# Mean and variance of a second layer norm: two summing passes on ScalarE in place of VectorE's statistics instructions

**Profile.** How to read it: one execution, slowest core, us unless ns; L and a number is a source line. 1 busy time by engine, 2 the same in 40 slices (tenths; PEclk the granted TensorE clock), 3 DMA queues, 4 the chain that set the end, 5 groups by cost and what they waited for, 6 DMA issues and landing times. The chain is left out here.

```text
span 494.4 us, 12031 instructions
## 1 busy us (share of the span) xinstructions
PE 423.0 (86%) x2640; PEld 281.8 (57%) x2640; DVE 452.0 (91%) x3171; ACT 342.2 (69%) x557; POOL 282.1 (57%) x592
## 2 busy tenths in 40 slices
PE   0558999999999999999999999999999999995221
PEld 0338666656665667556665667656666666662100
DVE  5457889999999999999999999999999999999960
ACT  1654666877888778877888778777788779652440
POOL 3570323457656665667566665667656666556460
PEclk9969999999999999999999999999999999997855
DMA  8948704442244423453254423542245410000000
GB/s 276 330 177 300 275 23 162 161 160 83 89 172 172 132 66 143 170 161 97 81 170 170 136 72 132 170 170 95 85 160 170 161 41 20 14 11 12 11 11 21
DMA packets 20207, 62.53 MB, mean 126 GB/s; under 512 B 2209, under 2 KB 16596, under 8 KB 16596
## 3 DMA queue, kind: packets, MB, share of 16 engines
q1 hardware_dynamic: 20180, 62.24, 36.7%
HBM read 55.42 MB, written 3.41 MB: 119 GB/s over the span
## 5 line engine op out<-in xcount | busy, mean ns | idle before, releaser
L945 PE MATMUL agg_ps<-hi,mask 128*128 128x257 f16 x676 | 154.4, 275 | 9.4 <-DVE mask L659 9.4
L944 PE MATMUL agg_ps<-lo,mask 128*128 128x256 f16 x650 | 147.3, 275 | 3.0 <-DVE lo L682 2.9
L547 ACT ACTIVATE sim_sb<-sim_ps,wsim_scale 128x512 f32<-128x512 f32 x104 | 71.1, 684 | 56.6 <-PE sim_ps L986 53.9
L761 DVE MATCH_REPLACE8 rest<-s,sim_sb 128x128 f32<-128x128 f32 x416 | 110.0, 275 | 0.0
L756 DVE MAX8 s<-sim_sb 128x8 f32<-128x128 f32 x416 | 89.5, 277 | 0.8 <-ACT sim_sb L547 0.7
L986 PE MATMUL sim_ps<-wsim_hi,x2t_hi 128*128 128x512 f16 x208 | 80.2, 385 | 11.2 <-POOL x2t_lo L417 9.6
L766 DVE MAX8 s<-rest 128x8 f32<-128x128 f32 x416 | 89.5, 277 | 0.0
L986 PE MATMUL sim_ps<-wsim_lo,x2t_hi 128*128 128x512 f16 x208 | 79.8, 384 | 0.0
L986 PE MATMUL sim_ps<-wsim_hi,x2t_lo 128*128 128x512 f16 x208 | 79.6, 383 | 0.0
L945 PEld LDWEIGHTS agg_ps<-hi,mask 128*128 128x128 f16 x676 | 68.3, 101 | 18.2 <-issue 9.9
L944 PEld LDWEIGHTS agg_ps<-lo,mask 128*128 128x128 f16 x650 | 64.2, 99 | 11.3 <-issue 3.7
(11 more groups left out here) (115 smaller groups left out, 765.5 us busy)
## 6 DMA issues: line engine op xcount, KB each, us to landing
raw<-in_adj_t SPq DMA_DIRECT2D x26, 1664.0 KB, 7.1
xs_cur<-xs SPq DMA_DIRECT2D x26, 128.0 KB, 6.9
x_cur<-in_x SPq DMA_DIRECT2D x25, 128.0 KB, 6.6
out_x<-out_sb SPq DMA_DIRECT2D x25, 128.0 KB, 5.9
xs<-in_x SPq DMA_DIRECT2D x3, 768.0 KB, 6.3
x<-in_wq_t SPq DMA_DIRECT2D x1, 2048.0 KB, 13.4
x<-in_keys_t SPq DMA_DIRECT2D x1, 1024.0 KB, 16.9
xs<-in_x SPq DMA_DIRECT2D x1, 896.0 KB, 7.1
```

The lines of the kernel that those rows point to most:

```text
L547: act.activation(sim_sb[:, b, 4 * g:4 * g + 4], sim_ps[g % 2][:], ACT.Copy, scale=wsim_scale[:, 2:3]).then_inc(sim_ready, 1)
L761: done[k] = signal(dve.match_replace(rest[:, k], best[k][:, 0:8], sim_sb[:, b, q], TAKEN), sb_)
L944: pe.matmul(agg_ps[b][:, 0:D], mask[:, b, c], lo[:, c], start=False, stop=False)
L945: mm = pe.matmul(agg_ps[b][:, 0:D + 1], mask[:, b, c], hi[:, c, 0:D + 1], start=(c == 0), stop=(c == T - 1))
```

**Old kernel.**

| | before |
|---|---|
| median of 3 runs | 496.51 us (496.27 to 496.64) |
| span of the profiled execution | 494.4 us |
| PE (TensorE) busy | 423.0 us, 86% |
| DVE (VectorE) busy | 452.0 us, 91% |
| ACT (ScalarE) busy | 342.2 us, 69% |
| POOL (GpSimd) busy | 282.1 us, 57% |

**Computes.**

```python
def _layernorm(x, axis=-1, eps=1e-05):
    m = jnp.mean(x, axis=axis, keepdims=True)
    v = jnp.var(x, axis=axis, keepdims=True)
    return (x - m) / jnp.sqrt(v + eps)
...
        agg = mask @ x / jnp.maximum(deg, 1.0)
        self_f = x @ W_self + b_self
        nb_f = agg @ W_nb + b_nb
        combined = jnp.concatenate([self_f, nb_f], axis=-1)
        out = combined @ W_comb + b_comb
        return jax.nn.relu(out)
...
        sim = jnp.einsum('pbnhd,hkpd->pbnhk', q, keys)
        sx, ix = jax.lax.top_k(sim[0], TOPK)
        sy, iy = jax.lax.top_k(sim[1], TOPK)
        all_scores = (sx[..., :, None] + sy[..., None, :]).reshape(b, n, HEADS, TOPK * TOPK)
        scores, pk_idx = jax.lax.top_k(all_scores, TOPK)
...
    x = x + _L0_gnn_ref(_layernorm(x, axis=-1), adj, ...)
    x = x + _L0_ffn_ref(_layernorm(x, axis=-1)[None], ...)[0]
```

**Change tried.**

`stats` and `mean_and_variance` (one bn_stats and one bn_aggr per tile) leave VectorE. ScalarE gets `sum_of`, a pass that sums `x1`, and `squares_of`, a pass that sums squared differences from the mean; GpSimd forms the negative mean between them. In a step `sum_of` stands between the two halves of `mask_inv`, and `squares_of` behind the second.

```diff
+            def mean_of(t):
+
+                at_least(pool, x2_ready, t)
+                wait_apart(pool, sum_ready, t + 1, apart_pool)
+                pool.tensor_scalar(neg_mean[:], x1_sum[:], -1.0 / D, None, ALU.mult).then_inc(mean_ready, 1)
+
             def rstd_of(t):
 
-                at_least(pool, x2_ready, t)
-                wait_apart(pool, mv_ready, t + 1, apart_pool)
-                pool.tensor_scalar(veps[:], mvb[:, 1:2], EPS, UP ** -2, ALU.add, ALU.mult).then_inc(veps_step, 1)
+                wait_apart(pool, squares_ready, t + 1, apart_pool)
+                pool.tensor_scalar(veps[:], square_sum[:], UP ** -2 / D, EPS * UP ** -2, ALU.mult,
+                                   ALU.add).then_inc(veps_step, 1)
...
-                pool.tensor_scalar(shift[:], mvb[:, 0:1], rstd[:], -1.0, ALU.mult, ALU.mult).then_inc(rstd_ready, 1)
+                pool.tensor_tensor(shift[:], neg_mean[:], rstd[:], ALU.mult).then_inc(rstd_ready, 1)
...
                 if live(2):
                     residual(i + 2, b)
+                    mean_of(i + 2)
                 if live(-1) and live(0):
                     weigh(i - 1)
...
+            def sum_of(t):
+
+                wait_apart(act, x1_ready, t + 1, apart_act)
+                act.activation(junk[:], x1[:, bass.ds(t, 1), :].rearrange("p o d -> p (o d)"), ACT.Identity,
+                               accum_out=x1_sum[:]).then_inc(sum_ready, 1)
+
+            def squares_of(t):
+                wait_apart(act, mean_ready, t + 1, apart_act)
+                act.activation(junk[:], x1[:, bass.ds(t, 1), :].rearrange("p o d -> p (o d)"), ACT.Square,
+                               bias=neg_mean[:], accum_out=square_sum[:]).then_inc(squares_ready, 1)
...
                 if live(4):
                     mask_inv(i + 4, b, 0)
+                if live(2):
+                    sum_of(i + 2)
+                if live(4):
                     mask_inv(i + 4, b, 1)
+                if live(2):
+                    squares_of(i + 2)
                 if live(1):
                     keep_sim(i + 1, 1 - b, 3)
...
-            def stats(t):
-                wait_apart(dve, x1_ready, t + 1, apart_dve)
-                dve.bn_stats(st6b[:], x1[:, bass.ds(t, 1), :].rearrange("p o d -> p (o d)")).then_inc(st_step, 1)
-
-            def mean_and_variance(t):
-                wait_apart(dve, st_step, t + 1, apart_dve)
-                dve.bn_aggr(mvb[:], st6b[:]).then_inc(mv_ready, 1)
...
-                if live(2) and live(0):
-                    take(i, b, b, 0, lambda: stats(i + 2), lambda: mean_and_variance(i + 2))
-                elif live(0):
+                if live(0):
                     take(i, b, b, 0)
-                elif live(2):
-                    stats(i + 2)
-                    mean_and_variance(i + 2)
```

More of the change, by code:

```diff
@@ L117, in graph_and_experts @@
         r1 = sb("r1", [P, D])
-        st6b = sb("st6b", [P, 6])
-        mvb = sb("mvb", [P, 2])
+        junk = sb("junk", [P, D])
+        x1_sum = sb("x1_sum", [P, 1])
+        neg_mean = sb("neg_mean", [P, 1])
+        square_sum = sb("square_sum", [P, 1])
         veps = sb("veps", [P, 1])
@@ L189, in graph_and_experts @@
             sem("tp_done"), sem("lhs_ready"), sem("ob_done"), sem("r1_ready"), sem("x1_ready"))
-        st_step, mv_ready, veps_step, rstd_ready, x2_ready = (
-            sem("st_step"), sem("mv_ready"), sem("veps_step"), sem("rstd_ready"), sem("x2_ready"))
+        sum_ready, mean_ready, squares_ready, veps_step, rstd_ready, x2_ready = (
+            sem("sum_ready"), sem("mean_ready"), sem("squares_ready"), sem("veps_step"), sem("rstd_ready"),
+            sem("x2_ready"))
         x2hi_ready, x2lo_ready = sem("x2hi_ready"), sem("x2lo_ready")
@@ L465, in _ @@
             residual(0, 0)
+            mean_of(0)
             rstd_of(0)
@@ L636, in _ @@
             relu(0)
+            sum_of(0)
+            squares_of(0)
             for n in range(4, PH // 2):
@@ L888, in _ @@
             largest(4)
-            stats(0)
-            mean_and_variance(0)
             for n in range(5, PH // 2):
```

**Estimate beforehand.** The prediction took a dependence loop closing once per tile, not busy VectorE, as the bound: 24 tiles x 1.45 us = 35 us, added to 496.5 us, gave 531 us, range 519 to 540.

**Effect.** Change in run time: +5.7%.

The changed kernel took 525.71 us (525.51 to 525.96, 4 runs), and the kernel before, run beside it, 496.44 us (496.27 to 496.64). The ratio is 1.0571, with a 95% interval of 1.0543 to 1.0598: slower by 29.3 us. The forecast was 531 us, with a range of 519 to 540. The 13 later runs of the kernel before, made beside the experiments, lie in two groups, 496.2 to 496.5 us and 497.6 to 498.0 us, so a difference of 1.5 us between single runs says nothing here.

A forecast was written before the change was run, and what follows sets the result against it.

The forecast's parts named there:

- the ring: Steady loop: a dependence loop closing once per tile with hardly any slack, through statistics and rstd, so added latency delays TensorE's next tile.
- x2 and its transposition: Steady loop, between rstd on GpSimd and x2t_lo: claimed as links of the once-per-tile dependence loop, keeping their length.
- VectorE's relief: Statistics leaving VectorE: 0.43 + 0.17 us per tile, about 0.5 us with overlap, forecast to become idle time, not speed.
- ScalarE's order: Sum after the first mask inversion, squares after the second, ending near 226.1; veps starts about 226.3 instead of 224.76.
- GpSimd's weighting: GpSimd step ahead of veps, held back by the mean: forecast to be done by the time veps starts.
- The delay of 1.45 us per tile: Steady loop: veps 1.5 us later, everything behind it unchanged in length, so TensorE starts each next tile about 1.45 us later.
- 24 tiles at the full delay: Steady loop: statistics of 24 or so tiles each pay the delay, 24 x 1.45 = 35 us.
- The first tile, set aside as prologue at no cost: Prologue: the first tile's statistics were left out of the count of 24 or so tiles, with no cost added.

**Why the prediction was right, and where its terms were off.**

The main cause of the 29.3 us: the statistics lie on a ring of dependences that closes once per tile, and the change made it longer. The ring runs from the similarity matmuls through combine, ReLU, residual, statistics, veps (variance plus epsilon, GpSimd's first step towards the reciprocal root) and rstd on GpSimd, and GpSimd's chain of weights to x2t_lo, for which the next tile's matmuls wait. From ReLU to veps it took 3.17 us before and 4.29 us after; the other parts kept their lengths within 0.02 us, and the period went from 15.84 to 16.98 us. From the first ReLU of the steps to the last that made 23.5 us. Another 5.8 us were lost in the prologue: about 4.0 us by the order of the same passes for the first tile, and 1.7 us by a slower clock that is not put down to the change.

- **That the ring would set the end, in spite of a VectorE that is 99.69% busy: right.** With both ScalarE passes made but their sums read by nobody, and VectorE's statistics kept in the ring, the kernel took 497.04 us, 1.0002 times the kernel before (0.9988 to 1.0016). So it isn't ScalarE's added work that costs. The forecast named x2 and its transposition as links of the ring too. They had slack: in the changed kernel x2t was there at 243.60 us and x2t_lo started at 245.13 us, right behind GpSimd's weights, and with the unread passes x2 came later behind veps (1.80 against 1.59 us) at no cost.
- **That VectorE's relief would turn into idle time: right.** VectorE's busy share fell to 91.68%. With the two statistics instructions put back as dead work the time was 525.15 us, not more than the 525.71 us without them. They were 0.40 us of busy time per tile, where about 0.5 us had been forecast.
- **That ScalarE's order makes the delay: right in kind.** With the second mask inversion moved from between the sum and the squares to behind the copies of x2t, the kernel took 516.55 us; ReLU to veps fell from 4.29 to 3.94 us and the period from 16.98 to 16.61 us. That is 0.35 of the 1.12 us. How the other 0.77 us divide among the first inversion ahead of the sum, the two passes, the mean between them and the weighting was not measured by a run. GpSimd's weighting was forecast to be done before the squares are, and in the changed kernel it was; with the inversion gone it was the last before veps.
- **The delay of 1.45 us per tile: mis-sized, it was 1.12 us.** The forecast's own rows gave 1.5 us, and 1.45 us were taken without a reason. The sum was priced like the normalisation, at 0.60 us, and whole durations were strung together. The pass takes 0.41 us plus 0.19 us for reading the accumulator, but instructions overlap at their ends, and from the sum's start to the next instruction's there are 0.40 us (238.06 to 238.46). The first inversion takes 1.16 us in this count, where about 1.27 us had been allowed. From the first inversion's start to veps 3.87 us were forecast, and 3.51 us measured (2.33 us before the change). The Trainium skill, ScalarE: Activation LUTs, section "What ACT_TABLE_LOAD costs", gives an activation with constant scale and bias 186 ns plus 0.833 ns per element, and about 93 ns more for each operand that is a pointer to one value per partition. By it, 256 elements are estimated at 399 ns with none, 493 ns with one and 586 ns with two. This trace agrees: 0.41 us for the sum, 0.50 us for the squares with their bias, 0.60 us for the normalisation with both.
- **24 tiles at the full delay: a little too many.** The forecast multiplied the delay by 24 tiles. The first five periods of the steps grew by 3.2 us together and the last two by 1.05 us together, not by 1.14 us each, and the 24 periods by 23.5 us where 35 us had been forecast.
- **The first tile, set aside as prologue at no cost: missed, worth about 4 us.** The changed kernel makes the two passes for the first tile between ScalarE's copies of the folded weights. ScalarE waited there for x1 (1.36 us) and for the mean (0.54 us) ahead of copies that TensorE needed. TensorE idled for 2.17 us, and then had a granted clock of 0.66 and 0.50 in two stretches of 2 us (0.50 is its lower level, 1.2 of 2.4 GHz). With only this moved behind the copies the kernel took 520.95 us, and the steps began 4.2 us earlier.

The miss of 11.5 us in the steps and that of 5.8 us in the prologue have opposite signs and partly cancel. That 531 us lies only 5 us from the measured 525.7 us is luck to that extent.

One piece of the prologue is not put down to the change. In the profiled execution after, the granted clock was 0.98 from 32 to 36 us, 0.87 from 36 to 40 us and 0.70 from 40 to 44 us, where it was 0.84, 1.00 and 1.00 before, and tile 0's ReLU started 1.7 us later (47.98 against 46.26 us). The instructions up to there are the same. The kernel with the second inversion moved has the same prologue as the changed one and had a clock of 1.00 from 36 to 44 us. Its steps began 4.2 us later than before, which is the order's share alone. The kernel with the first tile's passes moved had 0.89 and 0.68 in these two stretches, and its steps began 1.6 us later than before. What makes this early clock fall in some executions stays open. So up to 1.7 of the 29.3 us may not belong to the change.

**What to carry to other kernels.**

A busy share of 99.7% says that an engine has no slack, not that work taken from it shortens the time: follow the dependences of one tile round to the next tile, and see whether the replacement lengthens that ring. If it does, price the place in the other engine's order as well as the work itself: here one inversion of 1.16 us between the two passes made 0.35 of the 1.12 us. Look at the one-time copy of the same code in the prologue as well; here, a wait in ScalarE's fixed order left TensorE idle for 2.17 us, and its clock fell behind that.

**What the runs showed of the hardware.**

- Each ScalarE pass with an accumulated sum has an instruction of its own behind it, ACTIVATION_READ_ACCUMULATOR, of 0.19 us (about 0.1 us from its start to the next one's). The profile of the kernel after counts 661 instructions on ScalarE against 557: four more for each of 26 tiles.
- TensorE's granted clock fell to 0.66 and then 0.50 behind 2.17 us of idle time in the prologue, and 16 matmuls of one fold took 3.14 us there, against 1.95 us at the full clock in the same kernel.
